# Rotary pair swap: 64 stream shuffles on VectorE replaced by matmuls with a permutation matrix on TensorE

### What is the reference?

```python
def _rotate_every_two(x):
    r = jnp.stack((x[..., 1::2], x[..., ::2]), axis=-1)
    return r.reshape(x.shape)

def _apply_rotary(x, sin, cos):
    sin = jnp.repeat(sin[None, :, None, :], 2, axis=3)
    cos = jnp.repeat(cos[None, :, None, :], 2, axis=3)
    return x * cos + _rotate_every_two(x) * sin
...
q = (hidden_states @ Wq).reshape(b, s, HEADS, HEAD_DIM)
k = (hidden_states @ Wk).reshape(b, s, HEADS, HEAD_DIM)
v = (hidden_states @ Wv).reshape(b, s, HEADS, HEAD_DIM)
q = jnp.concatenate([_apply_rotary(q[..., :ROT], sin, cos), q[..., ROT:]], axis=-1)
k = jnp.concatenate([_apply_rotary(k[..., :ROT], sin, cos), k[..., ROT:]], axis=-1)
logits = jnp.einsum('bhqd,bhkd->bhqk', q, k)
logits = jnp.where(causal, logits, MASK_VAL)
logits = logits / jnp.sqrt(jnp.float32(HEAD_DIM))
attn = jax.nn.softmax(logits, axis=-1)
out = jnp.einsum('bhqk,bhkd->bhqd', attn, v)
out = out.transpose(0, 2, 1, 3).reshape(b, s, e)
return out @ Wo
```

### What does the change do?

The constant array gets a 128x128 matrix `swap` with ones at (p, p xor 1), so it grows to 944 columns. The two shuffles of each step leave VectorE. In their place TensorE does two F32 matmuls with that matrix as the stationary operand, `qs` and `ks` as the moving ones, and the same two banks as the output; they stand between the probability-times-V products and strip 3j+2. From j = 1 on they wait for the additions of the step before, which read these banks, and each waits for its sine product. The wait at the block's edge asks for six results in place of seven.

```diff
@@ constants()
     put("mean", np.full((P, P), 1.0 / E))
+    swap = np.zeros((P, P))
+    swap[np.arange(P), np.arange(P) ^ 1] = 1.0
+    put("swap", swap)
@@ tensor engine, step j = 0
                                 if b >= 1:
-                                    upd(b - 1, 24 + 7)
+                                    upd(b - 1, 24 + 6)
                                 strip_pair(b, 0, 0, (0, 1), xh, xl, normed(b, 0), L=0)
@@ tensor engine, after the products of probabilities and V
                             ins_.then_inc(s_pv, 1)
                         if j < KC:
+                            if j >= 1:
+                                pe.wait_ge(s_rot, b * 16 + 2 * j)
+                            for t, (src, off) in enumerate(((qs, 1), (ks, 2))):
+                                pe.wait_ge(s_qk, b * 16 + 2 * j + off)
+                                mm(psx[:, t, :], C("swap"), src[:, :], start=True, stop=True).then_inc(s_perm, 1)
+
                             if j >= 1:
                                 pe.wait_ge(s_v, b * KC + j)
                             strip(b, 3 * j + 2, 0, 2, xh, xl)
@@ vector engine
-                            for t, xsin in enumerate((qs, ks)):
-                                v.wait_ge(s_qk, b * 16 + 2 * j + 1 + t)
-                                if j >= 1:
-                                    v.wait_ge(s_rot, b * 16 + 2 * j - 1 + t)
-                                v.stream_shuffle(psx[:, t, :], xsin[:, :], [n ^ 1 for n in range(32)]).then_inc(s_perm, 1)
```

### Where does the old version spend its time?

One profiled execution on the slowest core, in us unless ns is written; L12 is line 12 of the kernel. 1 busy time (PEld: TensorE's weight loads), 2 busy tenths in 40 slices (PEclk: granted clock), 3 DMA queues, 4 the chain that ended last, 5 costly groups with the idle time before them and its releaser, 6 DMA issues.

```text
span 4589.3 us, 61781 instructions
## 1 busy us (share of the span) xinstructions
PE 4232.7 (92%) x23256; PEld 2813.1 (61%) x23280; DVE 2972.1 (65%) x3223; ACT 1924.9 (42%) x2873; POOL 2360.7 (51%) x1017
## 2 busy tenths in 40 slices
PE   0897899999999999999999999999999999999998
PEld 0554677754457777754457777754457777754467
DVE  7987546559963546459953547469953547469953
ACT  1111323367742323367742324367732324467731
POOL 3443333358863333358863333368863333368852
PEclk9988999999998999999998999999998999999998
DMA  1112322320022222310022222310022222310021
GB/s 41 37 38 92 103 75 73 120 68 17 14 69 83 92 76 71 118 66 17 14 69 87 92 75 71 121 61 14 14 74 87 89 79 73 115 61 14 16 80 61
DMA packets 95230, 302.64 MB, mean 66 GB/s; under 512 B 11408, under 2 KB 15632, under 8 KB 92688
## 3 DMA queue, kind: packets, MB, share of 16 engines
q1 hardware_dynamic: 85776, 282.56, 18.5%
q10 hardware_dynamic: 9216, 16.78, 1.0%
HBM read 253.16 MB, written 46.14 MB: 65 GB/s over the span
## 4 chain that ended last, share of the span: by engine, by line
PE 81%; DVE 13%; issue 2%; ACT 1%; POOL 1%; DMA 1%; SPq 0%; DVEq 0%; ACTq 0%; POOLq 0%
PE psg L820 38%; PE psx L989 9%; PE psg L1004 7%; DVE sb_wst L1488 6%; PE psg L847 5%; PE psx L835 3%; PE psg L856 2%; PE psx L802 2%; PE psg L809 1%; PE psg L1018 1%; PE psx L933 1%; PE psg L966 1%; PE psx L1031 1%; PE psg L1015 1%; PE psx L1119 1%
## 5 line engine op out<-in xcount | busy, mean ns | idle before, releaser
L502 POOL TENSOR_TENSOR sb_wl<-sb_raw,sb_wh 128x1024 fp32r<-128x1024 f32 x388 | 962.6, 2484 | 1781.8 <-ACT sb_wh L569 1781.7
L1488 DVE TENSOR_TENSOR_SCAN sb_wst<-sb_dA,psx 128x1024 f32<-128x1024 f32 x512 | 1140.1, 2271 | 36.7 <-ACT sb_dA L692 23.7
L989 PEld LDWEIGHTS psx<-sb_dgB,sb_duT 64*128 64x128 f32 x4096 | 358.7, 189 | 526.4 <-DVE sb_wst L1488 266.3
L692 ACT ACTIVATE sb_dA<-sb_dlt,sb_a_sb 128x504 f32<-128x504 f32 x1024 | 646.4, 705 | 61.1 <-DVE sb_wst L1488 55.4
L989 PE MATMUL psx<-sb_dgB,sb_duT 64*128 64x256 f32 x4096 | 590.6, 408 | 85.8 <-DVE sb_wst L1488 83.9
L569 ACT ACTIVATE sb_wh<-sb_raw 128x1024 fp32r<-128x1024 f32 x388 | 408.3, 1053 | 612.6 <-PE psg L820 335.3
L536 POOL TENSOR_TENSOR sb_wst<-sb_wst,sb_cb_lo 128x1024 f32<-128x1024 f32 x256 | 599.6, 2365 | 89.6 <-DVE sb_wst L1488 89.6
L536 POOL TENSOR_TENSOR sb_wst<-sb_wst,sb_cb_hi 128x1024 f32<-128x1024 f32 x256 | 598.5, 2358 | 75.4 <-DVE sb_wst L1488 75.4
L1004 PE MATMUL psg<-sb_wst,sb_cst 64*64 64x512 f32 x4096 | 564.3, 624 | 10.3 <-POOL sb_wst L536 9.6
L820 PE MATMUL psg<-sb_xh,sb_wh 128*128 128x512 f32 x2112 | 547.4, 402 | 0.0
L820 PE MATMUL psg<-sb_xh,sb_wl 128*128 128x512 f32 x2112 | 522.5, 389 | 0.0
(11 more groups left out here) (250 smaller groups left out, 5768.1 us busy)
## 6 DMA issues: line engine op xcount, KB each, us to landing
sb_raw<-in_w SPq DMA_DIRECT2D x360, 512.0 KB, 3.3
sb_raw<-w_ffn_dequantized SPq DMA_DIRECT2D x32, 512.0 KB, 3.2
gates<-sb_gt ACTq DMA_DIRECT2D x64, 256.0 KB, 2.2
sb_gin<-gates SPq DMA_DIRECT2D x64, 256.0 KB, 2.6
h_after_tok<-sb_hT SPq DMA_DIRECT2D x4, 2048.0 KB, 14.6
sb_u<-h_after_tok SPq DMA_DIRECT2D x4, 2048.0 KB, 8.3
h_after_tok<-sb_h SPq DMA_DIRECT2D x4, 2048.0 KB, 8.4
sb_h<-h_after_tok SPq DMA_DIRECT2D x4, 2048.0 KB, 7.8
```

What stands on the lines that cost most here:

```text
L502: pool.tensor_tensor(rest(b, i0), raw[:, i0 % RAW, :, :], high(b, i0).bitcast(F32), ALU.subtract).then_inc(s_wl, 1)
L692: ins_ = A(dA[:, (m * NQ + k) % RING, :, n, 1:S], dlt[:, m % 2, :].rearrange("p (b s) -> p b s", b=NB)[:, :, 1:S], ACT.Exp, scale=a_sb[:, ...
L989: ins_ = mm(psx[:, 2 * j + r, :].rearrange("p (a t e) -> p a t e", a=8, e=2)[:, :, :, e], duT[r0:r0 + 64, m % 2, i * P:(i + 1) * P], dgB[r ...
L1488: v.tensor_tensor_scan(wst[:, x, 4 * j:4 * j + 4, :, :].rearrange("p b n s -> p (b n s)"), dA[:, x, 4 * j:4 * j + 4, :, :].rearrange("p b ...
```

### How long did it take before?

| what | value |
|---|---|
| median of 3 runs | 4591.1 us (4581.76 to 4591.75) |
| the profiled execution | 4591.1 us, of which span 4589.3 us |
| TensorE busy | 4232.7 us (92% of the span) |
| TensorE weight loads | 2813.1 us (61%) |
| VectorE busy | 2972.1 us (65%) |
| ScalarE busy | 1924.9 us (42%) |
| GpSimd busy | 2360.7 us (51%) |
| mean granted TensorE clock | 0.963 of full speed |

### What was expected?

TensorE, busy throughout the steady attention stretches, was taken to bound the kernel. 48.2 us (steady swaps) + 16.4 (j = 0) + 3.7 (clock) = 68.3, added to 4591.1, gave 4659.4 us; range 4645 to 4680.

### Did it help?

| | before | changed |
|---|---|---|
| median, and lowest to highest of 4 runs | 4586.4 us (4579.9 to 4591.8) | 4658.6 us (4654.2 to 4661.4) |
| profiled execution | 4591.1, span 4589.3 | 4655.0, span 4653.2 |
| VectorE busy in the span | 2972.1 | 2944.0 |
| TensorE busy in the span | 4232.7 | 4288.1 |
| mean granted clock | 0.963 | 0.962 |

What follows compares the result with a forecast made beforehand.

Steps and rivals of the forecast that it cites:

- TensorE bounds the stage, the shuffles end on nothing: Steady attention stretches: TensorE busy all 20.40 us, 2.1 us of room behind the shuffles, so removing them gains nothing.
- D: Rival: VectorE held the stage at the first pair of heads, so faster by at most 13.2 us, 4578; chance 0.03.
- E: Rival: no difference, 4591, the swaps going into hidden room in TensorE's modelled busy time; chance 0.03.
- The price of a swap is its spacing, 0.86 us: Steps j = 1 to 7: each two-pass swap costs TensorE 0.86 us; 28 stretches x 1.72 = 48.2 us.
- B: Rival: swaps cost more than spacing, 4680 by durations, or 4669 with 0.35 us gaps before K's swap; chance 0.12.
- C: Rival: swaps cost less, one pass each at 0.23 us, 4621, or the clock no longer falls, 4651; chance 0.07.
- The swap of K finds its sine ready, with 0.36 us of cover: Steps j = 1 to 7: TensorE reaches K's swap at 1.76 us, its sine ready at 1.40, so nothing to pay.
- VectorE about 39 us less busy: Attention stage: removed shuffles held VectorE 1.21 us per pair of heads, 32 times, 39 us; expected as a sign.
- At j = 0 TensorE waits for the sines: 4.1 us a block and the clock: First pair of heads: swaps ahead of strip 2 wait for late sines, 16.4 us over four blocks, clock +3.7.
- The clock falls in each of four blocks: Behind the j = 0 wait: half rate costs 2.2 us a block, 8.8, less 5.1 from old dips: +3.7 us.
- The edge's wait and the wider constant cost nothing: Block edge: looser wait gains nothing; constant array: swap matrix taken as 0, bounds 0 to 0.5 us.
- The stage passes this on whole, and nothing else changes: Stages behind attention start from its end in the same order, so the whole 68.3 us reaches the total.

Runs made afterwards that it cites:

- e6: Changed kernel with neither shuffles nor swaps, the sine product added unswapped: 4566.4 us, ratio 0.9956 to before.
- e4: Changed kernel with each swap matmul issued twice: 4707.7 us, ratio 1.0262 to before.
- e5: Changed kernel with qs, ks and the swap matrix typed fp32r, for single-pass swaps: 4637.1 us, ratio 1.0112 to before.
- e3: Changed kernel with the two swaps at j = 0 placed behind strip 2 instead of ahead of it: 4622.0 us, ratio 1.0077 to before.
- e8: Changed kernel with the reciprocal-root steps of each block's first norm leaving results in PSUM: 4624.5 us, ratio 1.0085 to before.
- e1: Kernel before with only the wider constant array and the looser wait at the block's edge, shuffles kept: 4585.9 us, ratio 1.0000.
- e7: Kernel before with the reciprocal-root steps of each block's first norm leaving results in PSUM: 4574.5 us, ratio 0.9977.

### Why was the prediction right, point by point?

The forecast was 4659 us and slower; 4658.6 was measured. The agreement to half a microsecond is luck: the forecast added 68.3 us to a starting time of 4591.1, and what was measured is 72.2 us on top of 4586.4. The increase was 4 us too small and the starting time 5 us too high. The terms are what can be judged.

- *TensorE bounds the stage, the shuffles end on nothing.* Shown: steps of 20.40 us with and without them (before, e6), and of 22.10 us, all busy, after. The e6 rows rule out D, and the steps E.
- *The price of a swap is its spacing, 0.86 us.* Shown by the steps (1.70 us for two calls, 28 times that is 47.6 us, against 48.2 forecast) and by e4 (1.73 for two more). The sum of durations (B) is refuted, and one pass a call (C) by the 128 records. A detail was off: in the steps j = 1 to 7 the first pass of the swap of Q, right behind the products, lasts 697 ns, not 590.
- *The swap of K finds its sine ready, with 0.36 us of cover.* Right, and closer than it read: the weight load did wait 0.24 us, which cost nothing, and e5, which takes 0.63 us of cover away, pays 0.3 us a step.
- *VectorE about 39 us less busy.* Behind the filter stage it is 34 us (2598.8 to 2565.2): a steady step has 1.03 us less, not 1.21, because the two additions used to overlap their neighbours and stand apart now. Nothing hangs on it, but the size was off.
- *At j = 0 TensorE waits for the sines: 4.1 us a block and the clock.* The first swap waited 3.7 us in each block. The stretches grew by 5.1, 4.9, 4.7 and 4.9 us, 19.6 in all, against 16.4 + 3.7 = 20.1. An estimate from the stretches by clock splits them otherwise: the swaps and strip 2 ran 2.8 us at half rate in block 0 and 5.4 in each other block, which loses 9.5 us, less the 4.8 us that the dips of before had cost (1.6 in each of blocks 1 to 3). So the clock took 4.7 us and the waiting and the swaps 14.9, where 3.7 and 16.4 were forecast: two small errors of opposite sign. e3 and e8 take the wait away in two ways, and the loss goes with it.
- *The clock falls in each of four blocks.* It did: 0.66 over 5 us in block 0, which had kept 1.00 before, and 0.57 over 7 us in block 2. The rule of the Trainium skill ("TensorE: Matmul & The Clock Gate", section "HAM oscillation — how this bites in real kernels") that a long enough wait between bursts of matmuls sends the array back to half rate held here in four cases of four, after 3.7 us each.
- *The edge's wait and the wider constant cost nothing.* Shown by e1, to within 4 us.
- *The stage passes this on whole, and nothing else changes.* This is the step that missed. Behind the attention the changed kernel's trace has 4.4 us more, most of it in one block at a lower clock, and in e3, e5 and e8 stages without any edit are up to 3 us longer or shorter in a block. The sum took the clock as a matter of the new wait alone. What decides where it falls in those later stages is open: I can only show that it did (0.94 against 1.00 for the same 211 matmuls).

### What carries over to other kernels?

Before moving work from one engine to another, look in the stage itself for the engine without idle time: here one view of a 20.40 us step said that VectorE's 1.2 us were free and TensorE's 1.7 us were not, while both engines' shares of the whole span looked alike before and after. A new instruction in the order of the bounding engine costs its spacing, and besides that any wait that it brings ahead of work which used to cover it; at the first step of a block that wait was a quarter of the loss, and moving it behind one strip took it away. When one operation lasts four times as long as its like, ask what runs beside it: the answer was worth 11 us here, in a kernel that keeps its shuffles.

### What did the runs show of the hardware that was not expected?

- Beside a GpSimd split that has already begun, the place of the operands decided how long the 128x512 F32 scaling step took: 2.50 us in SBUF and 0.70 us in PSUM, against 0.43 us in SBUF with no split beside it. The operation ahead of it in before (L1284, both inputs in SBUF), which had started 0.2 us before the split, kept its 0.69 us.
- An edit in one stage moved the half-rate stretches of far stages. Taking four waits of 3.7 us out of the attention (e3, e8) gave 30 to 31 us in the traces, of which some 21 lie between the norm and the first transposes and some 10 in stages that were not edited. The feed-forward stage took 55.8 us at a granted clock of 1.00 and 58.4 to 58.6 at 0.94, the latter in one block of the changed kernel, of e4 and of e7 and in all four of e5.
- The filter stage, with the same work in each kernel but for one small copy in e5, ended between 458.3 and 469.5 us in ten profiles. A difference of a few microseconds between two spans is not to be read before that stage is set aside.
